# Causal triangles of the attention scores: from mask matmuls on TensorE to a selection on POOL

**Trace summary.** One profiled execution on the slowest core, in us unless ns is written; L12 is line 12 of the kernel. 1 busy time (PEld: TensorE's weight loads), 2 busy tenths in 40 slices (PEclk: granted clock), 3 DMA queues, 4 the chain that ended last, 5 costly groups with the idle time before them and its releaser, 6 DMA issues.

```text
span 539.9 us, 14778 instructions
## 1 busy us (share of the span) xinstructions
PE 472.1 (87%) x5104; PEld 358.7 (66%) x5104; DVE 352.6 (65%) x1064; ACT 279.9 (52%) x642; POOL 194.7 (36%) x220
## 2 busy tenths in 40 slices
PE   3889999999979999999999999997988989999810
PEld 3778999898734555555555555553556979999800
DVE  5855555756757788888888888879524575555511
ACT  0132555565445566666665666664474555566400
POOL 5471743342044343112212221101770026047863
PEclk9777999999975899999999999999698989999965
DMA  8972333257414344343233333320111113234152
GB/s 278 386 263 69 117 95 100 66 146 225 140 44 146 99 136 123 120 121 101 86 122 94 93 123 119 118 69 5 52 52 55 50 55 114 70 94 123 47 155 68
DMA packets 73607, 61.24 MB, mean 113 GB/s; under 512 B 8008, under 2 KB 65736, under 8 KB 73280
## 3 DMA queue, kind: packets, MB, share of 16 engines
q1 hardware_dynamic: 69440, 51.90, 31.1%
q0 software_dynamic: 4096, 8.40, 5.3%
HBM read 31.43 MB, written 28.84 MB: 112 GB/s over the span
## 4 chain that ended last, share of the span: by engine, by line
PE 62%; DVE 16%; DMA 6%; issue 5%; ACT 4%; POOL 3%; SPq 2%; DVEq 1%; POOLq 0%
PE pM L766 13%; PE pE L753 13%; PE pO L898 7%; DVE nmax L1303 6%; PE pM L857 4%; PE pE L882 3%; PE pA L820 3%; POOL xh_all L433 3%; PE pE L795 3%; PE pM L832 3%; ACT region L598 2%; PE pE L832 2%; PE pB L745 2%; PE pC L911 2%; PE pC L934 2%
## 5 line engine op out<-in xcount | busy, mean ns | idle before, releaser
L543 ACT ACTIVATE region<-pE,region 128x128 f32<-128x128 f32 x368 | 105.0, 369 | 90.8 <-PE pE L753 88.6
L1303 DVE TENSOR_REDUCE nmax<-pM 128x2 f32<-128x512 f32 (+1 forms) x174 | 111.4, 682 | 37.1 <-PE pM L857 36.3
L598 ACT ACTIVATE region<-pE 128x1024 f32<-128x1024 f32 x93 | 95.3, 1025 | 57.1 <-PE pE L882 55.4
L753 PE MATMUL pE<-region 128*128 128x128 f32 x736 | 99.7, 279 | 2.3 <-DVE region L1193 2.3
L766 PE MATMUL pM<-w_sb,region 128*128 x736 | 100.2, 281 | 1.3 <-ACT region L543 0.9
L753 PEld LDWEIGHTS pE<-region 128*128 128x128 f32 x736 | 91.6, 195 | 3.0 <-DVE region L1193 2.5
L766 PEld LDWEIGHTS pM<-w_sb,region 128*128 128x128 f32 x736 | 91.8, 196 | 2.2 <-issue 2.0
L433 POOL DMA_INDIRECT xh_all<-slot_y,slot_i x64 | 62.0, 969 | 66.8 <-DMA slot_y<-region 49.2
L421 POOL DMA_INDIRECT slot_x<-xh_all,slot_i x64 | 62.7, 980 | 52.8 <-DVE slot_i L1171 34.6
L1193 DVE COPY region<-w_sb 128x644 f32 x92 | 50.5, 548 | 39.1 <-issue 36.0
L898 PE MATMUL pO<-region,vaug 128*32 128x256 f32 (+1 forms) x1024 | 57.9, 346 | 0.0
(11 more groups left out here) (137 smaller groups left out, 609.5 us busy)
## 6 DMA issues: line engine op xcount, KB each, us to landing
qs<-stack_q SPq DMA_DIRECT2D x32, 192.0 KB
ks<-stack_k SPq DMA_DIRECT2D x32, 192.0 KB
region<-slot_x SPq DMA_DIRECT2D x92, 64.0 KB, 1.9
slot_y<-region SPq DMA_DIRECT2D x92, 64.0 KB, 1.8
slot_x<-region SPq DMA_DIRECT2D x2, 1728.0 KB, 8.9
stack_q<-parts SPq DMA_DIRECT2D x16, 192.0 KB, 2.1
stack_k<-parts SPq DMA_DIRECT2D x16, 192.0 KB, 2.2
w_sb<-in_w1b SPq DMA_DIRECT2D x1, 2576.0 KB
```

The source lines that it names most:

```text
L543: i = nc.scalar.activation(hT[c % 2][:, k, :], pE[:, (c % 2) * 512 + k * P:(c % 2) * 512 + (k + 1) * P], ACT.Gelu, bias=w1_st[c % 4][:, F ...
L598: nc.scalar.activation(dst, score_banks(B, u).rearrange("p (a b t) -> p a b t", a=2, t=w), ACT.Exp).then_inc(s["e_sb"], 1)
L753: i = pe.matmul(pE[:, (c % 2) * 512 + k * P:(c % 2) * 512 + (k + 1) * P], w1_st[c % 4][:, k * P:(k + 1) * P], xsT[c % 2], start=True, stop ...
L1303: V.tensor_reduce(nmax[r][:, blk, hh, g0:g0 + n], banks[u % 2].rearrange("p (n w) -> p n w", w=w), AX.X, ALU.max, negate=True).then_inc(s[ ...
```

**Old kernel.**

- median of 3 runs: 536.39 us (536.14 to 539.04)
- profiled execution, its own time: 541.7 us
- its span: 539.9 us
- PE busy: 472.1 us (87%)
- DVE busy: 352.6 us (65%)
- ACT busy: 279.9 us (52%)
- POOL busy: 194.7 us (36%)
- triangle matmuls into pE (the scores), line 832: 372, 25.7 us busy
- triangle matmuls into pM (the maxima), line 832: 360, 29.8 us busy

**Reference program.**

```python
def attn(x, Wq, Wk, Wv, Wo):
    q, k, v = (proj(W) for W in (Wq, Wk, Wv))        # B, H=16, T=256, hd=8
    scores = einsum('bhqd,bhkd->bhqk', q, k) * hd ** -0.5
    scores = scores - slopes * where(causal, dist, 0)
    scores = where(causal, scores, -inf)
    out = einsum('bhqk,bhkd->bhqd', softmax(scores), v)
    return out.reshape(B, T, D) @ Wo.T

x = x + 0.5 * moe(layernorm(x))
x = x + attn(layernorm(x))
x = x + 0.5 * moe(layernorm(x))
```

**Modification.** The four mask matmuls of each score unit are taken out, and the first score matmul of each bank starts the accumulation. POOL gets a new function, `cut`: when ScalarE has written a unit's exponentials, an `affine_select` in place keeps the elements whose query is not before the key and sets the others to 0, over the diagonal 128 x 128 block of every head (512 elements per partition in units 0 to 3, 1,024 in units 4 and 5). `attend` waits for the six selections instead of the six exponentials. The triangles of the maxima stay on TensorE.

```diff
@@ POOL @@
+            def cut(B, u):
+                r = B[1] % 2
+                pool.wait_ge(s["e_sb"], at(B, 6, u + 1))
+                if u < 4:
+                    p = pt0[r][:, u, :, :, 0:128].rearrange("p a b t -> p (a b) t")
+                else:
+                    p = pt1[r][:, u - 4, :, :, :].rearrange("p a b t -> p (a b) t")
+                nc.gpsimd.affine_select(p, p, [[0, p.shape[1]], [1, 128]], ALU.is_ge, 0.0, 0, -1).then_inc(s["e_cut"], 1)
...
             def pool_step(B):
...
                 if isinstance(B[0], int) and B[1] < 4:
                     for t in range(GT[0][0] + ROWS * B[1], GT[0][0] + ROWS * (B[1] + 1)):
                         gather(0, t, got_y[1 + B[1]])
+                cut(B, 0)
                 if has(B, 3):
                     low(nxt(B, 3))
+                cut(B, 1)
+                cut(B, 2)
                 if has(B, 4):
                     power(nxt(B, 4))
                 if has(B, -2):
                     r_power(nxt(B, -2))
+                cut(B, 3)
+                cut(B, 4)
+                cut(B, 5)
                 if is_step(B, 13):
                     scatter(1, 0, 0, GT[1][0] // 2)
@@ TensorE, scores @@
-                for hh in range(2):
-                    for c in range(2):
-                        triangle(v[64 * c:64 * c + 64, hh, :, 64 * c:64 * c + 64], mask_k, hh, n)
                 for j in range(n):
                     for hh in range(2):
                         i = pe.matmul(v[:, hh, j, :], ks[r][hh * 64:hh * 64 + KE, g0 + j, k0:k0 + 128],
-                                      qs[r][hh * 64:hh * 64 + KE, g0 + j, 256 - w:256], start=False, stop=(j == n - 1), skip_group_check=True)
+                                      qs[r][hh * 64:hh * 64 + KE, g0 + j, 256 - w:256], start=(j == 0), stop=(j == n - 1), skip_group_check=True)
@@ TensorE, attend @@
-                    pe.wait_ge(s["e_sb"], at(B, 6, 6))
+                    pe.wait_ge(s["e_cut"], at(B, 6, 6))
```

More of the change, by code:

```diff
@@ L105, in build @@
         mask_q = cb_sb[:, 384:448]
-        mask_k = cb_sb[:, 448:512]
         xh_all = sb("xh_all", [P, NT, D])
@@ L198, in build @@
             hi rest mid lo v_ps v_sb xt_ps xt_sb qk_ps ln_pow ln_xh
-            m_ps m_neg m_split mt_ps mt_sb e_ps e_sb pv_ps pv_sb back_ps o_rec o_nrm ot_ps ot_sb wo_ps x_attn
+            m_ps m_neg m_split mt_ps mt_sb e_ps e_sb e_cut pv_ps pv_sb back_ps o_rec o_nrm ot_ps ot_sb wo_ps x_attn
             res_x stats aggr veps mchain
@@ L1520 @@
     i = np.arange(P)
-    cb = np.zeros((P, 512), f32)
+    cb = np.zeros((P, 448), f32)
     cb[:, 0:128] = np.eye(P)
@@ L1525 @@
     cb[:, 384:448] = np.where(i[None, :64] > i[:, None] % 64, -1e30, 0)
-    cb[:, 448:512] = np.where(i[:, None] % 64 > i[None, :64], -1e30, 0)
     def three(a):
```

**Outcome.** The edit cost 3.6% of the run time.

The changed kernel takes 556.81 us (median of 4 runs, 554.63 to 557.03) against 536.34 us before: the ratio is 1.036, with an interval of 1.033 to 1.039. The profiled execution after took 554.63 us, its span is 552.9 us. (The profiled execution of before took 541.7 us, more than any of its timed runs, and its attention starts 3.5 us later than in the trace after, so the two traces are compared stage by stage and not by their spans.)

The account below looks back on a forecast made before the run. TensorE was taken to bound the attention steps. From 536.4 us, 14 us gained in 14 steps, 1 us lost in the gather steps and 10 us in the tail gave 533.4 us; predicted 533 us, range 523 to 549.

Parts of the forecast that it names:

- its triangles are worth 1.0 us of it: Attention steps, 15.58 us each: removing TensorE's triangles is worth about 1.1 us per step, counted as 1.0 us after longer waits.
- The selection costs POOL about 6 us per step: POOL, each step: six selections take an estimated 6 us, between 5 and 9 us, and fit beside 3 us of old work.
- The steady steps therefore gain 14 us: Attention on TensorE: 14 steps, each 1.0 us shorter without the triangles, gain 14 us.
- The four steps with gathers lose 1 us: First four steps, with five gathers each on POOL: they get tight with the selections added and lose 1 us.
- The tail costs 2C - 1.7 us: Batches 14 and 15: selections queue behind scatters on POOL, so TensorE starts batch 15's attention 10 us late for C = 6.
- The strongest way to the other side: Selection no faster than the two-input row: C 9 us, tail costs 16 us, gather steps some 8 us, kernel near 547 us.

Follow-up runs that it names:

- the kernel with both edits: Changed kernel with selections moved apart from VectorE's SBUF work, and batches 14 and 15 with triangles on TensorE and no selections: 537.46 us, ratio 1.004 to before.

**Why the prediction was wrong.**

The main cause: while POOL's selections run, several of VectorE's operations whose tensors all lie in SBUF are held up, and VectorE's maxima then hold TensorE up. The steady step, forecast to fall by 1.0 us, rose from 15.58 to 16.05 us; with the same selections moved to moments at which VectorE does no such work it fell to 14.91 us, exactly the step measured with no selections at all. The second cost of the change, 7.4 us, is the queue of the selections behind the scatters in the tail; it had been forecast, as 10 us.

- *TensorE bounds the steady step, and its triangles are worth 1.0 us of it.* Right in kind, too large: with neither triangles nor selections the step was 14.91 us, so 0.67 us. From the start of each triangle group to the start of its scores it was 0.18 or 0.19 us in four units and 0.23 and 0.24 us in two, 1.2 us in all and not 1.1 us; of this the prediction gave 0.1 us back to other waits, and it was 0.5 us: over eight steps TensorE's waits for exponentials and maxima grew from 3.8 to 8.2 us.
- *The selection costs POOL about 6 us per step and fits beside its 3 us of old work.* It cost 4.75 us and fits. For POOL alone this was right, and the attention did not wait for late selections in the steady steps.
- *The steady steps therefore gain 14 us.* This is the step that failed. The forecast treated POOL's time in the gaps as free so long as POOL itself kept up, and asked nothing about what VectorE would do beside it. The two operations that write the layer-normed tile `xh` went from 0.59 to 1.60 us and the last of the four that split the maxima into bf16 parts from 0.19 to 0.56 us, 1.37 us per step on an engine that was busy 104 of 125 us before. From step 4 to 12, where 8 us were to be gained, the kernel lost 3.6 us; without any mask on the scores it gained 5.2 us there.
- *The four steps with gathers lose 1 us.* This failed too: they lost 5.7 us against the trace of before, whose clock was low there, and 9.1 us against the kernel that keeps the triangles in these steps and in the last two. Behind five gathers POOL's selections and its subtraction run in one block over the split of the maxima, and a cast of 0.17 us took 1.64 us. With the selections from unit 2 on kept apart from VectorE's work and none in batches 14 and 15, these steps still took 63.2 us; with no selections in them 57.6 us. TensorE's granted clock differed as well (0.50, 0.96, 0.82 and 1.00 against 0.58, 1.00, 1.00 and 1.00), so what share of this is due to held operations, to the order on POOL and to the clock stays open.
- *The tail costs 2C - 1.7 us, C being six selections, 10 us for C = 6.* The path was right, the size of C too large: with C = 4.75 us it is 7.8 us, and the time from the first scatter to batch 15's product with v grew by 8.1 us. With the triangles kept and no selections for batches 14 and 15 the kernel fell by 7.7 us.
- *The strongest way to the other side: a selection as slow as the two-input row, 547 us.* The selection took a little over half of that per element (0.64 against 1.16 us for 512), and the kernel was still slower, 556.8 us: the way to the other side was not POOL's own speed.

The Trainium skill states a rule for this in the page "Advanced Engine Details and Errata", section "VectorE Performance Modes", Mode Summary: the second SBUF port of VectorE is shared with GpSimd, so GpSimd instructions and VectorE's two-port ones block each other; its section "GPSIMD Details" adds VectorE's instructions with two SBUF inputs. By that rule `xh` (one f32 SBUF input, output in SBUF) and the last split operation (two SBUF inputs) are open to it, and a reduction that reads PSUM is not. The trace agrees: 0.59 to 1.60 us and 0.19 to 0.56 us for the former, and 0.68 us in both kernels for the reductions. It does not show it for every instruction of POOL: in the first expert layer four operations of the form of `xh` began while POOL computed a power over 128 x 8 elements for 1.63 us, and took 0.34 us each, as elsewhere.

Together, the parts account for the loss: moving the selections apart gave 10.6 us, sparing batches 14 and 15 gave 7.7 us, both 19.3 us of the 20.5 us lost (medians of separate sets of runs), and sparing the four gather steps as well brought the kernel to 0.994 of the time before (0.988 to 0.999). By stages it is 9.1 us in the gather steps (against the kernel that keeps the triangles there), 3.6 us in the next eight and 7.4 us in the tail. What is left of the triangles' gain is small; six of the sixteen batches then still have their triangles.

**What to carry to other kernels.**

Work given to an engine with free time isn't free if it holds up another engine that is nearly the limit: before moving work to POOL, list which VectorE operations with all their tensors in SBUF run at that moment and how much slack VectorE has, not only how much POOL has. If the moved work has room to shift, one wait that keeps it apart from those operations can be worth more than its speed. And in an in-order queue, read what stands ahead of the new work at the ends of the pipeline (scatters, gathers): there the same instruction that is hidden in the middle is on the path.

**What the runs showed of the hardware that was not expected.**

- A selection of 512 f32 elements per partition took 0.64 us and one of 1,024 took 1.10 us, that is 0.90 ns per element and 0.18 us fixed. The first is a little over half of the 1.16 us that a two-input subtraction of 512 elements took on the same engine.
- A held VectorE operation can be held past the POOL instruction in which it began: a cast of 0.17 us that began 0.15 us into POOL's subtraction of 1.16 us took 1.64 us and ended 0.04 us after the selection that followed the subtraction. The two `xh` operations shown were held by one selection each (0.56 and 1.12 us).
- Tensors in SBUF alone don't make a VectorE operation stop: in the kernel with both edits two batch-norm statistics of `x_sb`, read from SBUF and written to SBUF, both began during a selection and took 0.49 us together, as elsewhere.
